# Small quantisation steps moved from VectorE to GpSimd, a copy written as a maximum, and value copies taken in twos

## What was changed

The null score is written by a maximum over an axis of one element, not by a copy. The values mixed in two units are copied from PSUM by one ACT operation (the two last units of the last pair still by one each). The 36 weight steps start one unit later. For three of the four key-value blocks, and for the first experts' w1 and w3, the two steps ahead of the reciprocal (span) and the four behind it (limits) go from DVE to POOL; the reciprocals stay on DVE. These steps, and the wide ones that need them, are spread over other units.

```diff
         def unit(u): ...
+        def alone(hp, u):
+            return hp == PAIRS_A - 1 and u >= 2
+        def mixes_copied(hp, u):
+            return hp * 2 + (u - 1 if alone(hp, u) else u // 2)
...
+        def row13(row):
+            return st[0][:, row, 0:2 * FG]
...
@@ POOL
             def scale13(n):
-                pool.wait_ge(ev("levels"), n + 2 if n else 1)
+                if n:
+                    pool.wait_ge(ev("levels"), n + 2)
+                else:
+                    pool.wait_ge(ev("inverse13"), 1)
...
+            def link(ins):
+                small[0] += 1
+                ins.then_inc(ev("pool_chain"), 1)
+                pool.wait_ge(ev("pool_chain"), small[0])
+            def kv_row(kv, half):
+                return lambda row: kv_stat[:, row, kv, half, :]
+            def span(row, ready, done):
+                pool.wait_ge(*ready)
+                link(pool.tensor_tensor(row(2), row(0), row(1), ALU.subtract))
+                pool.tensor_scalar(row(2), row(2), 1e-5, 1.0 / QMAX, ALU.max, ALU.mult).then_inc(ev(done), 1)
+            def limits(row, inverse, done):
+                pool.wait_ge(*inverse)
+                link(pool.tensor_tensor(row(4), row(1), row(3), ALU.mult))
+                link(pool.tensor_scalar(row(4), row(4), MAGIC, MAGIC, ALU.add, ALU.min))
+                link(pool.tensor_scalar(row(4), row(4), MAGIC - QMAX, None, ALU.max))
+                pool.tensor_scalar(row(5), row(4), -MAGIC, QMAX, ALU.add, ALU.add).then_inc(ev(done), 1)
+            def kv_span(kv, half):
+                span(kv_row(kv, half), (ev("kv_extremes"), order(kv, half)), "kv_span")
+            def kv_limits(kv, half):
+                limits(kv_row(kv, half), (ev("kv_inverse"), order(kv, half) + 1), "kv_limits")
...
             rope_keys(0, 0)
+            kv_span(1, 0)
             rope_sum(1, 0)
+            kv_limits(1, 0)
             rope_sum(1, 1)
             for n in range(UNITS_B):
                 if n:
                     normalise_b(n - 1)
+                if n == 2:
+                    kv_span(0, 1)
+                if n == 3:
+                    kv_limits(0, 1)
+                if n == 5:
+                    kv_span(1, 1)
+                if n == 7:
+                    kv_limits(1, 1)
                 if n // 2 + 2 < 2 * PAIRS_B:
                     rope_sum(n // 2 + 2, n % 2)
-                if n in (1, 5, 9):
-                    rope_keys(*{1: (1, 0), 5: (0, 1), 9: (1, 1)}[n])
+                if n in (1, 6, 10):
+                    rope_keys(*{1: (1, 0), 6: (0, 1), 10: (1, 1)}[n])
                 if n == 10:
+                    span(row13, (ev("extremes13"), 1), "span13")
+                if n == 11:
                     scale13(0)
+                    limits(row13, (ev("inverse13"), 1), "levels")
@@ ScalarE
             def mix_copy(hp, u):
                 i, bh, W = unit(u)
+                if not bh and not alone(hp, u):
+                    return
                 act.wait_ge(s_pv, hp * 4 + u + 1)
-                dst = ...[:, 2 * bh:2 * bh + 2, i, :]
-                act.activation(dst, ps[:, 6, 0:2 * P].rearrange("p (b c) -> p b c", b=2), ACT.Identity,
+                n = 1 if alone(hp, u) else 2
+                first = 2 * bh if alone(hp, u) else 0
+                dst = ...[:, first:first + 2 * n, i, :]
+                act.activation(dst, ps[:, 6, first * P:(first + 2 * n) * P].rearrange("p (b c) -> p b c", c=P), ACT.Identity,
...
-                if n in (2, 6):
-                    scale_kv(n // 6, 1)
+                if n in (3, 7):
+                    scale_kv(n // 7, 1)
...
-                if n in (0, 4, 8):
-                    dequantise_kv(*{0: (1, 0), 4: (0, 1), 8: (1, 1)}[n])
+                if n in (0, 5, 9):
+                    dequantise_kv(*{0: (1, 0), 5: (0, 1), 9: (1, 1)}[n])
@@ DVE
-                dve.tensor_copy(px[u][:, :, W].rearrange("p (h b) -> p b h", b=2), null_scores(hp, i, bh))
+                dve.tensor_reduce(px[u][:, :, W].rearrange("p (h b) -> p b h", b=2), null_scores(hp, i, bh).unsqueeze(3), AX.X, ALU.max)
...
-                    weight_step(hp * 8 + 2 * u)
+                    weight_step(hp * 8 + 2 * u - 2)
...
-                    weight_step(hp * 8 + 2 * u + 1)
+                    weight_step(hp * 8 + 2 * u - 1)
...
             def kv_min(kv, half, step):
...
-                step(dve.tensor_reduce(..., src, AX.X, ALU.min))
-                levels(kv_st(kv, half), ev("kv_inverse"), order(kv, half) + 1, step)
+                ins = dve.tensor_reduce(..., src, AX.X, ALU.min)
+                if order(kv, half):
+                    ins.then_inc(ev("kv_extremes"), 1)
+                else:
+                    step(ins)
+                    levels(kv_st(kv, half), ev("kv_inverse"), order(kv, half) + 1, step)
+            def kv_invert(kv, half, step):
+                dve.wait_ge(ev("kv_span"), order(kv, half))
+                row = kv_st(kv, half)
+                dve.reciprocal(row(3), row(2)).then_inc(ev("kv_inverse"), 1)
...
             def kv_low(kv, half, step):
                 dve.wait_ge(ev("kv_scaled"), order(kv, half) + 1)
+                if order(kv, half):
+                    dve.wait_ge(ev("kv_limits"), order(kv, half))
...
             kv_min(1, 0, link)
-            for hd in range(2):
-                for k in range(2):
-                    rope_q(1, hd, k)
+            rope_q(1, 0, 0)
+            rope_q(1, 0, 1)
+            kv_invert(1, 0, link)
+            rope_q(1, 1, 0)
+            rope_q(1, 1, 1)
             kv_low(1, 0, link)
...
-            between = {0: [(kv_max, 0, 1)], 1: [(kv_min, 0, 1)], 2: [(kv_low, 0, 1)], 3: [(kv_ints, 0, 1)], 4: [(kv_max, 1, 1)],
-                       5: [(kv_min, 1, 1)], 6: [(kv_low, 1, 1)], 7: [(kv_ints, 1, 1)],
-                       }
+            between = {0: [(kv_max, 0, 1)], 1: [(kv_min, 0, 1)], 2: [(kv_invert, 0, 1), (kv_max, 1, 1)], 3: [(kv_low, 0, 1)],
+                       4: [(kv_ints, 0, 1), (kv_min, 1, 1)], 5: [(kv_invert, 1, 1)], 7: [(kv_low, 1, 1)], 8: [(kv_ints, 1, 1)]}
...
-                if n == 8:
+                if n == 6:
                     max13(0)
                 if n == 9:
-                    min13(0)
-                    levels_c(0, slice(0, 2 * FG))
-                if n == 11:
+                    dve.tensor_reduce(row13(1), w13[0], AX.X, ALU.min).then_inc(ev("extremes13"), 1)
+                if n == 10:
+                    dve.wait_ge(ev("span13"), 1)
+                    dve.reciprocal(row13(3), row13(2)).then_inc(ev("inverse13"), 1)
+                if n == 12:
+                    dve.wait_ge(ev("levels"), 1)
                     low13(0)
-                if n == 12:
+                if n == 13:
                     ints13(0)
@@ TensorE
             def mix(hp, u):
...
-                if not (hp * 4 + u == 0):
-                    pe.wait_ge(s_oev, hp * 4 + u)
+                if mixes_copied(hp, u) and (not bh or alone(hp, u)):
+                    pe.wait_ge(s_oev, mixes_copied(hp, u))
...
-                            ins = pe.matmul(ps[hd * DH:(hd + 1) * DH, 6, b2 * P:(b2 + 1) * P], v_sb[:, t, :],
+                            at = 2 * bh + b2
+                            ins = pe.matmul(ps[hd * DH:(hd + 1) * DH, 6, at * P:(at + 1) * P], v_sb[:, t, :],
```

More of the change, by code:

```diff
@@ L445, in split @@
                 pool.tensor_tensor(x_lo[:, cols], xnT[:, cols], x_hi[:, cols].bitcast(F32), ALU.subtract).then_inc(ev(done), 1)
+            small = [0]
+            def link(ins):
[18 more added lines that the diff above has]
+                limits(kv_row(kv, half), (ev("kv_inverse"), order(kv, half) + 1), "kv_limits")
             root_of_variance(0)
@@ L503, in mix_copy @@
                 i, bh, W = unit(u)
+                if not bh and not alone(hp, u):
+                    return
                 act.wait_ge(s_pv, hp * 4 + u + 1)
-                dst = oT[:, hp, :].rearrange("p (b i c) -> p b i c", b=B, i=2)[:, 2 * bh:2 * bh + 2, i, :]
-                act.activation(dst, ps[:, 6, 0:2 * P].rearrange("p (b c) -> p b c", b=2), ACT.Identity,
+                n = 1 if alone(hp, u) else 2
+                first = 2 * bh if alone(hp, u) else 0
+                dst = oT[:, hp, :].rearrange("p (b i c) -> p b i c", b=B, i=2)[:, first:first + 2 * n, i, :]
+                act.activation(dst, ps[:, 6, first * P:(first + 2 * n) * P].rearrange("p (b c) -> p b c", c=P), ACT.Identity,
                                bias=vn_c[:, 0:1]).then_inc(s_oev, 1)
@@ L877, in weight_step @@
                 kind, i = count // W_STEPS, count % W_STEPS
-                if kind > 2:
+                if not 0 <= kind <= 2:
                     return
@@ L963, in kv_min @@
                 src = kvf(kv, half) if order(kv, half) else kv_psum(kv, half)
-                step(dve.tensor_reduce(kv_st(kv, half)(1).rearrange("p (t g) -> p t g", g=2), src, AX.X, ALU.min))
-                levels(kv_st(kv, half), ev("kv_inverse"), order(kv, half) + 1, step)
```

(7 more changed lines are left out.)

## The program it belongs to

```python
# first attention
sim = einsum('bhid,bjd->bhij', q, cat([null_k, k])) + cat([null_bias, bias])
attn = softmax(where(causal & mask, sim, neg)); out = layernorm((attn @ cat([null_v, v])) @ Wo)
# second attention and experts
def qgroup(w):                      # groups of 128
    scales = clip(wmax - wmin, 1e-05) / 15
    base = clip(round(-wmin / scales), 0, 15)
    return (clip(round(w / scales) + base, 0, 15) - base) * scales
xn = rms(h0, g1); q, k, v = (xn @ qgroup(w).T for w in (w_q, w_k, w_v))
k = qgroup(k); q, k = rope(q), rope(k); v = qgroup(v)
h = h0 + softmax(causal(q @ k.T / sqrt(128))) @ v @ qgroup(w_o).T
for e in range(8):
    moe += rw[:, e] * ((silu(hn @ qgroup(w1[e]).T) * (hn @ qgroup(w3[e]).T)) @ qgroup(w2[e]).T)
return x + h + moe
```

## The kernel as it stood

| | before |
|---|---|
| busy in the span: TensorE, DVE, ACT, POOL | 363.3, 327.5, 235.6, 170.9 us |
| first attention, 20 to 150 us: TensorE, DVE, ACT, POOL | 109.32, 100.30, 90.45, 62.79 us |
| second attention, 192 to 296 us: the same | 85.20, 77.57, 56.14, 62.88 us |
| experts, 296 to 436 us: the same | 128.93, 109.92, 65.58, 21.22 us |
| row maxima of units n = 0, 2, 4, 6, 8, 10, 12, 14 start at | 192.52, 204.50, 216.34, 229.51, 241.38, 256.52, 268.93, 280.07 us |
| one pair of heads, first attention, late pairs | 13.87 us (queries' products at 96.09, 109.96 and 123.83 us) |

### One profiled run, no edit

How to read it: one execution, slowest core, us unless ns; L and a number is a source line. 1 busy time by engine, 2 the same in 40 slices (tenths; PEclk the granted TensorE clock), 3 DMA queues, 4 the chain that set the end, 5 groups by cost and what they waited for, 6 DMA issues and landing times.

```text
span 436.4 us, 7607 instructions
## 1 busy us (share of the span) xinstructions
PE 363.3 (83%) x2626; PEld 289.9 (66%) x2626; DVE 327.5 (75%) x827; ACT 235.6 (54%) x737; POOL 170.9 (39%) x137
## 2 busy tenths in 40 slices
PE   1977888878998896375969859988988999999996
PEld 1654655645667784154858748877777878888885
DVE  4588799868775357799697877368959989986564
ACT  1266677759886335543664705475536524536431
POOL 4145455555444142546685568242350040130000
PEclk9989899989999998888898969999989999999999
DMA  5710111001100020000000001304102100000001
GB/s 153 233 33 22 34 31 44 21 26 42 33 25 2 2 84 0 2 2 0 0 0 2 2 0 43 86 2 123 47 0 86 43 2 0 2 2 3 0 10 39
DMA packets 20869, 13.93 MB, mean 32 GB/s; under 512 B 2392, under 2 KB 19936, under 8 KB 20832
## 3 DMA queue, kind: packets, MB, share of 16 engines
q1 hardware_dynamic: 16016, 10.25, 8.0%
q10 hardware_dynamic: 4816, 3.21, 2.5%
HBM read 12.92 MB, written 0.52 MB: 31 GB/s over the span
## 4 chain that ended last, share of the span: by engine, by line
PE 55%; DVE 26%; issue 6%; ACT 6%; POOL 5%; DMA 1%; DVEq 0%; ACTq 0%; POOLq 0%
PE ps L1308 4%; PE ps L1325 4%; PE ps L1630 4%; DVE px L826 4%; PE ps L1622 4%; PE ps L1502 4%; PE ps L1468 3%; POOL px L377 3%; PE ps L1508 3%; PE ps L1597 3%; PE ps L1601 3%; PE ps L1272 2%; PE ps L1598 2%; PE ps L1602 2%; PE ps L1290 2%
## 5 line engine op out<-in xcount | busy, mean ns | idle before, releaser
L377 POOL TENSOR_TENSOR px<-px,rec 128x1024 f32<-128x1024 f32 (+1 forms) x32 | 52.0, 1626 | 66.6 <-DVE rec L839 66.6
L719 ACT ACTIVATE oT<-ps,weight_stat 128x512 f32<-128x512 f32 x56 | 38.3, 686 | 50.8 <-PE ps L1598 50.6
L492 ACT ACTIVATE px<-px,negm 128x129 f32<-128x129 f32 (+1 forms) x128 | 56.6, 449 | 14.0 <-DVE negm L834 13.7
L1196 DVE SCALAR_TENSOR_TENSOR oT<-ps,weight_stat,oT 128x512 f32<-128x512 f32 x56 | 41.7, 748 | 22.1 <-ACT oT L719 18.4
L408 POOL TENSOR_TENSOR px<-px,rec 128x1024 f32<-128x1024 f32 (+1 forms) x16 | 30.4, 1902 | 36.6 <-DVE rec L1027 36.6
L1325 PE MATMUL ps<-pt,v_sb 128*64 128x128 f32 x384 | 29.9, 293 | 15.4 <-DVE pt L847 9.5
L1325 PEld LDWEIGHTS ps<-pt,v_sb 128*64 128x64 f32 x384 | 22.3, 144 | 27.3 <-DVE pt L847 17.5
L826 DVE CUSTOM_DVE_ANT_0 px<-ps,bias 128x128 f32<-128x128 f32 (+1 forms) x128 | 37.8, 349 | 0.0
L847 DVE COPY pt<-ps 128x512 f32<-128x512 f32 x32 | 22.0, 689 | 18.4 <-PE ps L1308 17.8
L1308 PE MATMUL ps<-identf,px 128*128 128x128 f32 x192 | 28.5, 286 | 4.9 <-POOL px L377 4.9
L1308 PEld LDWEIGHTS ps<-identf,px 128*128 128x128 f32 x192 | 21.8, 144 | 13.8 <-issue 9.8
(11 more groups left out here) (237 smaller groups left out, 968.3 us busy)
## 6 DMA issues: line engine op xcount, KB each, us to landing
wraw<-in_L_ffn_w SPq DMA_DIRECT2D x12, 192.0 KB, 2.6
bias<-in_fside_16xSxS ACTq DMA_DIRECT2D x7, 256.0 KB, 2.6
bias<-in_fside_16xSxS ACTq DMA_DIRECT2D x7, 128.0 KB, 2.1
k_rot<-in_L_ffn_w SPq DMA_DIRECT2D x2, 448.0 KB, 3.3
kv_sb<-in_L_ffn_w SPq DMA_DIRECT2D x2, 448.0 KB, 3.4
kv_sb<-in_L_ffn_w SPq DMA_DIRECT2D x4, 192.0 KB, 2.6
x_sb<-in_x SPq DMA_DIRECT2D x2, 256.0 KB, 2.8
wq_full<-in_L_cond_Wq SPq DMA_DIRECT2D x1, 512.0 KB, 4.6
```

The source lines that it names most:

```text
L377: pool.tensor_tensor(px[u][:, :, 0:W], px[u][:, :, 0:W], rec[u][:].unsqueeze(2).to_broadcast([P, 4, W]), ALU.mult).then_inc(s_norm, 1)
L492: ins = act.activation(px[u][:, k, 0:W + 1], px[u][:, k, 0:W + 1], ACT.Exp, bias=negm[u][:, k:k + 1], scale=-1.0, accum_out=sums[u][:, k:k ...
L719: act.activation(gate[n % NBUF], ps[:, 2 * (n % 2), :], ACT.Silu, scale=st[n // (2 * FG) % 2][:, 2, s:s + 1]).then_inc(ev("gate_ready"), 1)
L1196: dve.scalar_tensor_tensor(out=up[n % NBUF], in0=ps[:, 2 * (n % 2) + 1, :], scalar=st[n // (2 * FG) % 2][:, 2, FG + s:FG + s + 1], in1=gat ...
```

## Expected

The prediction took DVE's work on the chain as the bound in both attentions, much of the first's gain being hidden; 4 us there plus 4.5 us in the second, off 439.0, gave 430.5 us, range 424 to 436.5.

## Measured

The edit hardly moved the run time (+0.33%).

The changed kernel took 440.0 us (median of 20 runs, 437.0 to 441.38) beside 438.35 us for the kernel before (20 runs): a ratio of 1.0033, 95% interval 1.0018 to 1.0049. It is slower by a third of a per cent; 430.5 us had been forecast. The profiled execution took 440.22 us.

The account below looks back on a forecast made before the run.

Parts of the forecast that it names:

- the second attention's term: Second attention: scale steps moved from DVE to POOL, with the earlier query rotation, take 4.5 us off.
- The loss: Second attention: new round trips and two wide expert-weight steps moved to later units cost about 1 us.
- in gaps where POOL waits for DVE: Second attention: six moved steps run on POOL in such gaps, under 2 us in all.
- The saving: Second attention: moved steps save 1.3 us in the second key-value levels' units and 3.2 us in the expert ones.
- The 1 us ahead of the first unit: Second attention: the earlier query rotation ahead of the first unit gives some 1 us.
- The price of the steps: Second attention: a moved step on POOL costs near 0.23 us plus a link, six of them under 2 us.
- The first attention: First attention: null scores as maxima give DVE some 12 us back, mostly hidden; 4 us off the kernel.
- the copies of mixed values in twos: First attention: they free ScalarE, but a wait before a mix stays and its copy grows; about nothing gained.
- The guess that a reduction keeps its length beside POOL: First attention: the maximum on DVE keeps its length beside POOL, 32 of them costing about 5.4 us.
- The way to the other side: Reciprocals wait behind whole POOL operations, delaying normalises, while shorter null scores stay hidden: near 442 us; slower had chance 0.05.

Follow-up runs that it names:

- the second attention's part alone: Kernel before with only the second attention's moved small steps and the new places of the wide ones, first attention as before: 444.12 us, ratio 1.0090.
- the first part: Kernel before with only the null score as a maximum, mix copies in twos and weight steps one unit later: 437.56 us, ratio 0.9940.
- the reordered kernel: Changed kernel with four groups of small steps at other places in POOL's list, same operations and engines: 428.68 us, ratio 0.9725 to the kernel before.

## Review

### Why the prediction was wrong

**The main cause.** The change gains in the first attention (alone 0.9940 of the time before) and loses more in the second (alone 1.0090), because DVE waits there for small steps that stand at the wrong place in POOL's list. In five units DVE came to an operation whose input POOL computes in two to four steps of 0.20 to 0.29 us, and was idle for 3.85, 3.26, 2.51, 3.34 and 6.85 us, 19.8 us in all, while POOL first finished normalises, a query sum or the rotation of a block of keys. With the same steps on the same engine, but put ahead of those operations or into another unit, one wait of 1.90 us was left of the five and the kernel took 428.68 us, 0.9725 of the kernel before; as the change placed them it takes 1.0033.

**The step that failed** was the second attention's term: 1.3 and 3.2 us saved by the moved steps, about 1 us lost to new round trips and later wide steps, some 1 us won by the earlier query rotation ahead of the first unit, 4.5 us in all. With the second attention's part alone the kernel was 4.0 us slower, and three of the sizes were wrong.

The loss was put at about 1 us; DVE stood still for 19.8 us, and the three pairs of units that wait longest (2 and 3, 6 and 7, 10 and 11) became 13.1 us longer. The assumption behind it, that the steps would run "in gaps where POOL waits for DVE", did not look at the places in the diff. The gaps exist: POOL was idle for 2.67 us ahead of the normalise in unit 10, and the input was there. But POOL takes its list in order, and there the steps stood behind the normalise, a query sum and the key rotation, from 254.79 to 260.93 us.

The saving was put too low. The pairs of units in which DVE had done the steps (0 and 1, 4 and 5, 8 and 9) became shorter by 3.71, 2.13 and 3.84 us; the first of them, 11.98 us before, had not been counted, though DVE worked off the same kind of steps there, from 199.06 to 203.93 us. With the steps placed well, units 0 to 14 took 9.1 us less than in the kernel before, twice the 4.5 us of 1.3 and 3.2; how much of that is TensorE's fuller clock stays open.

The 1 us ahead of the first unit did not come. The score products did start 0.94 us sooner behind the first query product, but they ran at a granted clock of 0.50 where it had been 1.00, so the first row maximum came 0.68 us later.

**The price of the steps was right.** Near 0.23 us each had been read from a small POOL step of the kernel before; 0.20 to 0.29 us were measured, and six of them with their links took 1.75 us, where under 2 us had been estimated. On DVE the same steps took up to 1.29 us beside POOL. The work did become cheaper; its place made it dear.

**The first attention was right, a little too high.** 4 us had been counted; the maximum alone gave a ratio of 0.9921, about 3.5 us, and all of the first part 0.9940, about 2.6 us, within each other's intervals (by the medians both 3.1 us). As forecast, most of the 12.6 us that DVE got back (17.5 to 4.9 us over 32 operations) was hidden behind other waits, and the copies of mixed values in twos brought nothing that can be measured. The guess that a reduction keeps its length beside POOL held: 153 ns each, where the copy took up to 1.66 us. The Trainium skill's page "SBUF — State Buffer", section "SBUF: two separate sides", says that VectorE and GpSimd share one pair of ports, that an operation of VectorE in a two-port mode or with two inputs in SBUF needs it, the latter only against a GpSimd operation that reads SBUF, and that the later of the two waits for the whole of the other. This trace agrees: the copy went from 0.17 to 1.37 us beside a POOL normalise of 1.89 us and ended with it (119.99 and 119.96 us), the maximum stays at 0.15 to 0.16 us beside one. Which mode the copy ran in, the trace does not show.

**The way to the other side had been named**, reciprocals that wait behind whole POOL operations while the shorter null scores stay hidden, with a forecast of 442 us that was close to the 440.0 us measured. Its first half is what happened, its second is not: the null scores gained about 3 us. So the closeness is in part luck. Slower had been given one chance in twenty (and within 0.5%, where 1.0033 lies, 0.09), with the 3.19 us expert scaling as the example. No reciprocal stood behind that one. The key rotations and normalises were in plain sight in the loop of the diff.

**A rival that falls.** The Trainium skill's page "Perfetto Trace Analysis", section "Optimizing Scalar/DVE Operations", warns that moving work from VectorE to GpSimd may not help, since they share a port. Here the port was not what made the change lose: with the same operations on the same engines, only in another order, the kernel went from 1.0033 to 0.9725 of the time before.

### What to carry to other kernels

When small steps go to another engine, cost their place, not their length: write down when the input is ready, what stands ahead of them in that engine's list, and when the consumer comes to its wait. Put such a step ahead of the long operations of its unit, in a stretch where the engine is idle for a known reason, and put the consumer behind other work. A falling busy time on the engine that was relieved is no gain if a wait for the helper takes its place; look at the pace of each stage, where gains and losses show side by side.

### What the runs showed of the hardware that was not expected

A wait that leaves TensorE idle is paid a second time in the products behind it. In the changed kernel, behind the 6.35 us gap at 256.7 to 263.05 us, eight products of 128x256 took 3.02 us; in the second attention of the kernel before eight of them took 1.89 to 1.99 us. The granted clock of 256 to 268 us was 0.72 there, so part of that stretch ran at the lower level of 1.2 GHz. The kernel before shows the same behind shorter gaps: four such products took 1.73 and 1.91 us behind gaps of 3.46 and 4.61 us, and 1.02 to 1.13 us elsewhere. In the reordered kernel, whose longest gap was 2.19 us, the granted clock was 1.00 from 192 to 296 us, against 0.92 in the kernels before and after.
